# Twelve matmuls of a constant tile on TensorE ahead of the first chunk of x

## The edit

TensorE waits until GpSimd has written the tile of ones, multiplies it by itself eight times into 128 columns of PSUM bank 5, does the first of its two small products, then the second, and multiplies the ones four times more. Nothing reads these results; bank 5 is overwritten later by the destination rows.

```diff
+BUSY = (8, 4)
...
         @block.tensor
         def _(pe):
+            def keep_busy(n):
+
+                for _ in range(n):
+                    pe.matmul(ps[:, 5, 0:P], ones[:, :], ones[:, :], start=True, stop=True)
+
+            pe.wait_ge(consts, 3)
+            keep_busy(BUSY[0])
             pe.wait_ge(w_in, 32)
             pe.wait_ge(att_ready, 1)
             pe.matmul(att_psum, w_nat[:, :], att_cols[:, :], start=True, stop=True).then_inc(w_psum, 1)
 
             pe.wait_ge(w_ready, 3)
             pe.matmul(w_sums, ones[:, :], w_abs[:, :], start=True, stop=True).then_inc(w_psum, 1)
+            keep_busy(BUSY[1])
```

## The program it belongs to

```python
# x (8192,128), adj (8192,8192), 4 heads of 32 features
h_prime   = (x @ weight.T).reshape(n, heads, f_out)
alpha_src = sum(h_prime * att_src, -1)
alpha_dst = sum(h_prime * att_dst, -1)
C   = alpha_src[None, :, :] + alpha_dst[:, None, :]
tau = adj.T[..., None] * exp(maximum(0.2 * C, C))
z   = einsum('mnh,nhf->mhf', adj.T[..., None] * tau / sum(tau, 1), h_prime)
out = layernorm(x + z.reshape(n, heads * f_out) + bias)
```

## The kernel as it stood

| what | before |
|---|---|
| median of 3 runs | 268.15 us |
| profiled execution | 269.3 us |
| its span on the slowest core | 267.6 us (cores 263.1 to 267.6) |
| TensorE matmul busy | 227.3 us (85%) |
| VectorE busy | 229.8 us (86%) |
| ScalarE busy | 214.8 us (80%) |
| mean granted TensorE clock | 0.96 |
| share of the chain that ended last | TensorE 69%, ScalarE 11%, VectorE 9% |

### Its profile

How to read it: one execution, slowest core, us unless ns; L and a number is a source line. 1 busy time by engine, 2 the same in 40 slices (tenths; PEclk the granted TensorE clock), 3 DMA queues, 4 the chain that set the end, 5 groups by cost and what they waited for, 6 DMA issues and landing times.

```text
span 267.6 us, 11449 instructions; the slowest of 8 cores (263.1 to 267.6 us)
## 1 busy us (share of the span) xinstructions
PE 227.3 (85%) x5335; PEld 220.3 (82%) x5335; DVE 229.8 (86%) x303; ACT 214.8 (80%) x198; POOL 7.7 (3%) x20
## 2 busy tenths in 40 slices
PE   2799937449977998999899999998999799899970
PEld 1649837449977997999899999998999799898970
DVE  2457598789999999999999999999999978843785
ACT  1267761899999999999999999999999999941120
POOL 1004000000000000000000000000000000000121
PEclk9999995958999999999999999999999999999997
DMA  6994471300654444444455545544544454440011
GB/s 130 277 319 163 162 263 55 121 38 4 167 150 159 162 159 159 162 159 160 159 166 172 201 164 192 211 172 134 189 159 159 157 165 159 159 162 2 5 35 46
DMA packets 12751, 39.73 MB, mean 148 GB/s; under 512 B 1056, under 2 KB 3488, under 8 KB 12704
## 3 DMA queue, kind: packets, MB, share of 16 engines
q1 hardware_dynamic: 12416, 39.00, 43.9%
q10 hardware_dynamic: 288, 0.00, 0.1%
HBM read 38.47 MB, written 0.52 MB: 146 GB/s over the span
## 4 chain that ended last, share of the span: by engine, by line
PE 69%; ACT 11%; DVE 9%; issue 5%; DMA 4%; SPq 0%; POOLq 0%; DVEq 0%; POOL 0%; ACTq 0%
PE ps L325 41%; PE ps L329 20%; ACT masks L371 8%; PE ps L296 4%; PE ps L305 3%; DVE masks L457 2%; DMA adj_f<-in_xT 2%; DMA adj_f<-in_adj 2%; DVE masks L447 2%; DVE feat L468 1%; DVE val L461 1%; ACT feat L378 1%; DVE feat L499 0%; PE ps L283 0%; ACT L406 0%
## 5 line engine op out<-in xcount | busy, mean ns | idle before, releaser
L325 PE MATMUL ps<-feat,masks 128*128 128x66 f16 x4096 | 197.7, 195 | 20.5 <-DVE masks L457 7.8
L325 PEld LDWEIGHTS ps<-feat,masks 128*128 128x128 fp8e4 x4096 | 182.1, 99 | 19.7 <-issue 11.4
L371 ACT ACTIVATE masks<-d_rows,s_all 128x1024 fp8e4<-128x1024 f32 x134 | 179.7, 1554 | 1.1 <-PE ps L329 1.0
L329 PE MATMUL ps<-feat,adj_f 128*128 128x132 f16 x1024 | 146.8, 225 | 3.6 <-issue 3.6
L447 DVE TENSOR_SCALAR masks<-d_rows,s_all 128x1024 fp8e4<-128x1024 f32 x122 | 92.5, 863 | 3.8 <-ACT d_rows L392 3.6
L457 DVE TENSOR_TENSOR masks<-masks,adj_f 128x2048 f32<-128x2048 f32 x32 | 74.0, 2313 | 9.4 <-DMA adj_f<-in_adj 7.1
L329 PEld LDWEIGHTS ps<-feat,adj_f 128*128 128x128 fp8e4 x1024 | 67.1, 98 | 6.2 <-issue 6.2
L296 PE MATMUL ps<-w_ext,adj_f 128*128 128x136 f32 x128 | 18.0, 301 | 2.3 <-DMA adj_f<-in_xT 1.7
L461 DVE TENSOR_TENSOR val<-hs,wgt_n 128x1024 f32<-128x1024 f32 x16 | 20.0, 1252 | 0.0
L468 DVE TENSOR_TENSOR feat<-val,feat 128x1024 f16<-128x1024 f32 x16 | 20.0, 1252 | 0.0
L384 ACT ACTIVATE hs<-ps 128x408 f32<-128x408 f32 (+1 forms) x24 | 9.6, 473 | 12.6 <-PE ps L296 12.6
(11 more groups left out here) (56 smaller groups left out, 43.3 us busy)
## 6 DMA issues: line engine op xcount, KB each, us to landing
adj_f<-in_adj SPq DMA_DIRECT2D x32, 1024.0 KB, 5.2
adj_f<-in_xT SPq DMA_DIRECT2D x8, 512.0 KB, 10.3
xb<-in_x_own SPq DMA_DIRECT2D x1, 512.0 KB, 14.0
out_rows<-hs SPq DMA_DIRECT2D x4, 128.0 KB, 1.8
w_nat<-in_w_nat SPq DMA_DIRECT2D x1, 64.0 KB, 2.3
w_ext<-in_w_t SPq DMA_DIRECT2D x1, 64.0 KB, 3.2
bias_rows<-in_bias SPq DMA_DIRECT2D x1, 64.0 KB, 14.0
att<-in_att_src ACTq DMA_DIRECT2D x1, 0.5 KB, 2.2
```

The lines of the kernel that those rows point to most:

```text
L325: pe.matmul(ps[:, t, h * HALF:(h + 1) * HALF], m_f8[:, slot, nodes, h], feat[:, jt, h, level * HALF:(level + 1) * HALF], start=jt == 0 and ...
L329: mm = pe.matmul(ps[:, t, ALONE:SUMS], a_f8[:, slot, nodes, 3], by_level[:, jt, level, 1, :, :], start=False, stop=jt == NT - 1 and level ...
L371: op = act.activation(m_f8[:, i % RING, :, h], d_rows[:, h, :], ACT.Sigmoid, bias=s_all[:, i, h:h + 1], saturate=False)
```

## A guess before measuring

Where the change acts, the prediction took the kernel as bound first by the load of the first chunk of x, then by TensorE; 268.15 - 1.7 = 266.45, predicted as 266.5 us, between 265.4 and 268.2.

## Measured

Slower: a run takes 1.1% more time than it did.

The changed kernel takes 271.45 us (median of 12 runs, 270.04 to 273.55) against 268.44 us for the kernel before (12 runs, 267.36 to 270.35): ratio 1.0107, 95% interval 1.0079 to 1.0135. It is about 3 us slower. The profiled execution took 273.55 us, its slowest core (core 3) spans 271.8 us.

The account below looks back on a forecast made before the run.

Parts of the forecast that it names:

- the first projection ran at TensorE's lower clock level: Projection of chunk 0: 16 passes at 238 ns against 131 on chunk 1, read as the lower level after an idle TensorE.
- 1.7 us less: Projection of chunk 0: if the clock is up when x arrives, it takes 2.09 us in place of 3.81.
- a busy DMA as the reason: Slow projection of chunk 0: DMA load set aside as its cause, since DMA is as busy in later, quick stretches.
- the added products cost the start little: TensorE ahead of the first projection: the twelve products end between 7.5 and 8.7 us, around the arrival of x.
- I expect the 1.7 us to reach the end nearly whole: From first projection to kernel end: everything behind hangs on TensorE's order, later x chunks landed in time; 268.15 - 1.7 = 266.45.
- The way to a slower kernel that the prediction named: First projection: clock not up at 8 us, products end at 8.7 or later, projection 0.6 us late, as slow: 268.7 us.

## Looking back

### Why the prediction was wrong

The prediction was 266.5 us (265.4 to 268.2); the measured time is 271.45, against 268.44 for the kernel before. In what follows, the main loop is 64 tiles of 80 matmuls and 80 weight loads each, and a stop is a stretch of it in which TensorE runs no matmul. Times inside the kernel are means of the 8 cores in the profiles.

- Right: the first projection ran at TensorE's lower clock level, and products of ones ahead of it help. It fell from 3.76 to 2.37 us where 1.7 us less was expected; on some cores the higher level came only during the projection (2.85 us on core 3). The main loop starts 1.45 us earlier, 40.55 instead of 42.00 us. The prediction also set aside a busy DMA as the reason, by a row that does not show it (a stretch with a DMA share of 0.02); the changed kernel does: 2.12 us on core 0 at a share of 0.99.
- Right: the added products cost the start little. They ended at 7.1 to 7.5 us on five cores and at 8.4 to 8.6 on three, where 7.5 to 8.7 was expected; the projection starts at 8.17 us in place of 8.10.
- Wrong, and decisive: "I expect the 1.7 us to reach the end nearly whole". The step assumed that the later program only moves earlier and is else unchanged. But 48 instructions were put in front of it. **The main cause of the slowdown is the place of TensorE's instructions in the 256-instruction blocks in which they are fetched**: it moved by 0.30 tile against the loads of the adjacency, and TensorE then ran out of instructions twice in eight tiles instead of once. Tiles 16 to 56 went from 125.93 to 129.74 us, 3.8 us more, nearly all of it at these stops: the steps of over 0.25 us from one matmul's start to the next add up to 5.63 us before and 9.42 after, all others to 120.30 and 120.33. The kernel before with 48 idle waiting instructions in place of the products took 272.68 us against 269.32, and its tiles 16 to 56 the same 129.74 us. With all products and 16 waiting instructions more, which brings the old places back, it took 268.11 us, ratio 0.9964, and tiles 16 to 56 took 126.24 us.
- The sum, up to the last matmul: 1.45 us gained at the start, 0.66 lost in tiles 0 to 16, 3.81 in tiles 16 to 56, 0.07 gained behind: 2.95 us later; the medians differ by 3.01. Nothing behind tile 56 makes the stops good, because the last load of the adjacency is issued when TensorE starts that tile, and the last mask waits for that load on all 8 cores.
- The way to a slower kernel that the prediction named, a projection that starts late and as slow as before, at 268.7 us, did not happen; the loss was in a stage that was not looked at. The profile before did show the trace of it: six or seven stops per core behind tile 10 in which TensorE waited for nothing that the profile shows, nearly all of them eight tiles apart, in a TensorE that was 85% busy.

How the places decide: a fetch of a block lands 0.95 us after it begins, and TensorE goes on 1.2 to 1.6 us after that. A load of 1 MB every second tile (6.2 us) takes about 3.4 us, and a fetch asked for at its start waits for all of it: 3.4 + 0.95 + 1.4 = 5.75 us, an estimate from these figures, against 4.8 us in which TensorE runs a block without a stop (1.60 tiles of 3.02 us, from the run with loads half as long; 5.0 us on the average of the kernel before, stops included). Blocks start 1.60 tiles apart, so against a load every 2 tiles their starts take five places 0.4 tile apart. Shifted by 64 instructions (0.4 tile) the set is the same; shifted by 48, two of the five fall where the fetch comes late, and not one. With loads of 512 KB in place of 1 MB and TensorE's program unchanged, tiles 16 to 56 took 120.96 us and the stops in them fell from 7.49 to 0.36 us, so the wait behind the load is the cause, and not the fetch in itself. The Trainium skill, "Runtime: NRT & Kernel Launch", section "Instruction fetch mechanics", states that instructions are refilled in blocks of 16 KiB (256 instructions) by a DMA queue of the sequencer's own, the next one while the current one runs. The trace agrees: stops 1.60 tiles apart and packets of 16,384 bytes. The page calls the cost of a block's border mostly hidden; here it was mostly 0.5 to 1.2 us a stop where the fetch stood behind a load.

Not settled: why a fetch stands behind a load (the records show only that it begins about when the load ends), and how much of the 1.45 us gained at the start would reach the end with the instructions in their old places. The run with 16 waiting instructions more was 1.2 us faster than the kernel before (268.11 against 269.32 us), but in its profile the loop started 1.5 us later, not earlier.

### What to carry to other kernels

When a long unrolled program streams its instructions beside large loads, adding or removing a few dozen instructions anywhere ahead of the loop can cost more than they save, as here (1.45 us saved, 3.81 lost): compare the places of the stops for which the profile shows no reason ("issue"), counted in instructions, before judging the change itself. A control with the same number of idle instructions tells the two apart. Shorter loads took the stops away here, but the time only falls as far as the next engine allows: with the loads halved the kernel took 269.44 us, since ScalarE and VectorE had the last mask ready only 1.5 us earlier than before.

### What the runs showed of the hardware that was not expected

- A fetch of 16 KB of instructions began within 0.4 us of the end of a 1 MB load for 138 of 224 blocks before and 141 of 224 after (tiles 12 to 57, 8 cores; after, core 0: load to 179.11, fetch at 179.10; load to 193.02, fetch at 192.90).
- 48 instructions that do nothing, in idle time, cost 3.4 us of 269 by where they moved the others.
- The granted clock also took a value of 0.81, for up to 32 us at a time, in the profiles of all three experiments; those of the kernel before and of the changed kernel had none. With the 16 waiting instructions added, the two cores that had it in the main loop behind tile 16 took longer there (128.0 against 125.66 us for tiles 16 to 56). Why it came was not tried.
- After, on cores 3 and 5, a stop of 2.6 and 2.3 us at tile 15.69 was followed by 3.4 us at a granted clock of 0.50 (1.2 GHz): on core 3 it held 52 matmuls, where 90 are started in as long at 1.00. Core 7 had a stop of 2.0 us there and no such stretch. A stop of TensorE can cost twice.
